# Gated attention with routed experts on one core: the second block's routing moved to PSUM, GpSimd's weight splits placed behind its normalisation, the first block's choice made one block earlier

## The chip, the core and the metric

The kernel runs on one core of a Trainium2 chip. The metric is the time of one execution on the device in microseconds; less is better. The profile names the engines: PE is TensorE (matrix products), PEld its weight loads, DVE is VectorE, ACT is ScalarE, POOL is GpSimd, SP is the engine that issues most of the transfers. SBUF is the on-chip memory; PSUM, eight banks of 512 float32 columns on each of 128 partitions, is where TensorE writes.

## The reference

Sizes: 1024 tokens of 128, 6404 context rows of 96, one attention head of 128; 8 experts with 512 hidden columns, of which each token uses two. All in float32.

```python
def attention(image_features, text_features):
    query = image_features @ Wq + bq
    key = text_features @ Wk + bk
    value = text_features @ Wv + bv
    weights = softmax(query @ key.T / sqrt(128))
    return weights @ value

def experts(input_emb):
    route_w = softmax(input_emb @ Wr + br)                 # 8 per token
    _, topk_idx = top_k(route_w, 2)
    mask = one_hot(topk_idx, 8).sum(-2)
    routed = route_w * mask
    routed = routed / routed.sum(axis=-1, keepdims=True)
    h = relu(einsum('bsd,edh->ebsh', input_emb, W1) + b1[:, None, None, :])
    expert_out = einsum('ebsh,ehd->ebsd', h, W2) + b2[:, None, None, :]
    return einsum('bse,ebsd->bsd', routed, expert_out)

x = x + tanh(g_xattn) * attention(layernorm(x), ctx)
x = x + tanh(g_ffn) * experts(layernorm(x))
```

## The kernel before

The 1024 tokens are 8 tiles of 128, taken in three blocks of 2, 3 and 3 tiles (`BLOCK_TILES`; in the code b = 0, 1, 2, in this text the first, second and third block). The 6404 context rows are 51 chunks of 128, taken two at a time: 26 units per block. Everything runs under one numbering of units, and each engine has its own program, written out by hand, in which every wait is a semaphore.

In unit i TensorE makes the scores of two chunks (`scores`, L1281 to L1283: three products, since a float32 factor is held as a rounded part `hi` and a rest `lo`), ScalarE takes their exponentials twice (`ex_hi`, rounded, L782; in place in PSUM, L783), VectorE subtracts one from the other (`ex_lo`, L1052), and two units later TensorE multiplies both by the context (`values`, L1303 to L1305). While the first and second block run, TensorE also makes the scores from which VectorE takes the next block's row maximum (L1217, L872).

What comes behind a block's attention runs beside the next block's units. `post(b, i)` on each engine holds the steps, and the tables `POST_FIRST`, `POST_PLACED` and `POST_LAST` name the unit of each step for the first, second and third block. For the second block, beside the third block's units: projection and residual in unit 3, statistics in 4, then GpSimd's `rstd` (L520), `norm` on VectorE in 5 (`scale`, L928, three tiles), their transposes on TensorE in 6 (L1193), logits in 7, comparisons in 8 and 9 that give each expert's `rank` in a token, the marks `chosen` and `both` in 9 (L980 to L982), and in 11 two products with `both` on TensorE (`count`, L1339, L1340) that count, for each expert, the tokens ahead. Units 11 to 13 make from these counts a slot for each pair of a token and one of its two experts.

The first two blocks' tokens (5 tiles, `PLACED`) are written by GpSimd into their slots in memory, sorted by expert: ten indirect stores (`place_rows`, L615), for which it waits for the slots (unit 12). SP fetches the slots back tile by tile (L478), and TensorE transposes the first in unit 23 (`turn_slots`, L1349). Behind the attention come 17 such slot tiles, each for one expert, and then the third block's tokens, for which all 8 experts are computed.

The experts' weights replace the context in SBUF, while the third block still runs: ScalarE rounds W1 and W2 of expert e (`round_first`, L760, in the units of `ROUND_1`; `round_second`, L764), and the rests are subtracted by GpSimd for the first four experts (`split_weights`, L605 and L608, 128x512 each) and by VectorE for the last four. GpSimd's program in this stretch is one list: `rstd` of the second block, the eight subtractions in order, each behind its rounding, the ten stores. SP's list of weight and bias loads waits for some of these subtractions.

On VectorE `step(...)` adds a wait behind an instruction for that instruction's own end, so that the next may read its output. `lg`, `rank`, `cmp_gt`, `cmp_eq`, `full`, `place` and the other tiles of the routing lie in SBUF. PSUM bank 4 holds, in the second block, scores for the third block's maximum; it is next used by the slot tiles.

Of the kernel before, what the change touches and what calls it, by code (L numbers as in the profile page):

```python
# [18 lines left out]

# [13 lines left out]
P = 128  # L33
# [23 lines left out]
                  rank=18, weights=20, pick=21, share=23)  # L57
POST_PLACED = dict(u_copy=2, project=3, gate=3, residual=3, stats=4, scale=5, turn=6, logits=7, shift=7, compare=8, exp=8,
# [22 lines left out]
def attention_experts(nc, x, ctx, g_xattn, g_ffn, wq, bq, wk, bk, wv, bv, w1, b1, w2, b2, wr, br, out):  # L81
# [15 lines left out]
    PLACED = FIRST_TILE[-1]  # L97
    SLOT_TILES = (TOP * PLACED * P + E * (P - 1)) // P
# [47 lines left out]
    with ExitStack() as stack:  # L146
# [122 lines left out]
        tiles_of = sb("tiles_of", [P, E])  # L269
        tiles_before = sb("tiles_before", [P, E, E])  # L270
        first_of = sb("first_of", [P, E])
        end_of = sb("end_of", [P, E])
# [3 lines left out]
        place = sb("place", [P, PLACED, E])  # L276
        picked_place = sb("picked_place", [P, TOP, PLACED, E])
        slot_f = sb("slot_f", [P, TOP, PLACED])
# [111 lines left out]
        XS_BANK = UB[1][:, 0:P]  # L390

# [109 lines left out]
        def _(pool):  # L501
# [115 lines left out]

            for e in range(PLACE_BEHIND):
                split_weights(e)
            pool.wait_ge(slots_ready, 1)  # L620
            pool.wait_ge(zeroes_in, 16)
            pool.wait_ge(norm_ready, 2 * NB - 2)
# [220 lines left out]
        def _(dve):  # L843
# [61 lines left out]
            def post(b, i):  # L905
# [33 lines left out]
                if step_at(b, i, "shift"):  # L939
                    dve.wait_ge(logits_ready, b + 1)  # L940
                    dve.wait_ge(w_consts_in, 8 * 16)
                    step(nc.vector.tensor_tensor(lg[:, ts, :], bank[:, 0:nt * E].rearrange("p (t e) -> p t e", e=E),
                                                 br_sb[:, :].unsqueeze(1).to_broadcast([P, nt, E]), ALU.add))
                    step(nc.vector.tensor_reduce(lmax[:, ts], lg[:, ts, :], AX.X, ALU.max))
                    nc.vector.tensor_tensor(ld[:, ts, :], lg[:, ts, :],
                                            lmax[:, ts].unsqueeze(2).to_broadcast([P, nt, E]),
                                            ALU.subtract).then_inc(soft_in, 1)
                if step_at(b, i, "compare"):

                    own = lg[:, ts, :].unsqueeze(3).to_broadcast([P, nt, E, E])  # L950
                    other = lg[:, ts, :].unsqueeze(2).to_broadcast([P, nt, E, E])
                    nc.vector.tensor_tensor(cmp_gt[:, 0:nt, :, :], other, own, ALU.is_gt)
                    step(nc.vector.tensor_tensor(cmp_eq[:, 0:nt, :, :], other, own, ALU.is_equal))
                if step_at(b, i, "rank"):
                    dve.wait_ge(earlier_ready, 1)
                    step(nc.vector.tensor_tensor(cmp_eq[:, 0:nt, :, :], cmp_eq[:, 0:nt, :, :],
                                                 earlier[:, :, :].unsqueeze(1).to_broadcast([P, nt, E, E]),
                                                 ALU.mult))
                    step(nc.vector.tensor_tensor(cmp_gt[:, 0:nt, :, :], cmp_gt[:, 0:nt, :, :],
                                                 cmp_eq[:, 0:nt, :, :], ALU.add))  # L960
                    step(nc.vector.tensor_reduce(rank[:, ts, :], cmp_gt[:, 0:nt, :, :], AX.X, ALU.add))
                if step_at(b, i, "weights"):
                    dve.wait_ge(exp_ready, b + 1)
                    step(nc.vector.tensor_reduce(esum[:, ts], le[:, ts, :], AX.X, ALU.add))
                    step(nc.vector.reciprocal(einv[:, ts], esum[:, ts]))
                    step(nc.vector.tensor_tensor(le[:, ts, :], le[:, ts, :],
                                                 einv[:, ts].unsqueeze(2).to_broadcast([P, nt, E]), ALU.mult))
                if step_at(b, i, "pick"):
                    step(nc.vector.scalar_tensor_tensor(out=picked[:, ts, :], in0=rank[:, ts, :], scalar=2.0,
# [8 lines left out]
                if step_at(b, i, "choose"):  # L978
                    placed = rank[:, 0:PLACED, :]
                    nc.vector.tensor_scalar(chosen[:, 0, :, :], placed, 0.0, None, ALU.is_equal)  # L980
                    nc.vector.tensor_scalar(chosen[:, 1, :, :], placed, 1.0, None, ALU.is_equal)
                    nc.vector.tensor_scalar(both[:, :, :], placed, float(TOP), None, ALU.is_lt).then_inc(chosen_ready, 1)  # L982
                if step_at(b, i, "offsets"):

                    dve.wait_ge(rows_counted, 1)
                    dve.wait_ge(tables_ready, 1)
# [5 lines left out]
                                                 full[:, :].unsqueeze(1).to_broadcast([P, E, PLACED]), ALU.is_gt))  # L992
                    step(nc.vector.tensor_reduce(tiles_of[:, :], filled[:, :, :], AX.X, ALU.add))
# [528 lines left out]
```

## Time and profile before

| | us |
|---|---|
| median of 3 runs | 296.7 (292.39, 296.70, 299.65) |
| profiled execution | 293.29 |
| its span | 291.5 |
| TensorE busy | 271.7 (93%) |
| VectorE busy | 220.1 (76%) |
| ScalarE busy | 187.7 (64%) |
| GpSimd busy | 98.9 (34%) |

The profile is of one execution; its times count from the start of the span. In it the second block's units run from about 74 to 138 us and the third block's from 138 to 206 us. A timeline row gives start and duration of one instruction, or of several that follow each other (xN), and in brackets how long its engine stood idle ahead of it and what ended that. A row of the chain of waits gives the work that the end of the program depends on; "issue" is time for which the profile shows no cause. A few per cent of the records of matrix products can be missing.

### The profile page before, as it was taken

What the parts mean: (1) busy time and instruction counts of PE and PEld (TensorE: products, weight loads), DVE (VectorE), ACT (ScalarE), POOL (GpSimd) and SP (SyncE); (2) the same over time, 40 slices, a digit from 0 to 9 for tenths busy, and PEclk for the clock granted to TensorE, in tenths of its full rate; (3) what the DMA queues carried; (4) which work ended last, traced back from release to release, by engine and by line L of the source; (5) the groups of instructions that cost most, each with busy time, mean ns of one, the idle gap of its engine ahead of it and who ended that gap; (6) DMA issues with size and microseconds to landing.
All of it is one profiled execution on the core that took longest, in us unless ns stands there. A gap on an engine that the chain in (4) does not pass through costs nothing.

```text
span 291.5 us, 5078 instructions
## 1 busy us (share of the span) xinstructions
PE 271.7 (93%) x1667; PEld 248.3 (85%) x1667; DVE 220.1 (76%) x421; ACT 187.7 (64%) x339; POOL 98.9 (34%) x136
## 2 busy tenths in 40 slices
PE   7888999999999999999995979989999999994995
PEld 7656899999999999998994979978998988993994
DVE  4796989998688888897366599756787796553695
ACT  2982665556566665657674768968456556965891
POOL 3797999200000300000006154740026434474220
PEclk9999999999999999999997999999999999999899
DMA  6600010694000000000002041253101012141112
GB/s 195 241 2 0 1 58 19 163 306 120 0 2 0 0 3 0 0 3 0 0 2 72 0 145 32 96 179 109 48 11 37 27 39 81 31 98 38 56 40 87
DMA packets 18485, 17.08 MB, mean 59 GB/s; under 512 B 2410, under 2 KB 14940, under 8 KB 18460
## 3 DMA queue, kind: packets, MB, share of 16 engines
q1 hardware_dynamic: 17372, 15.31, 17.1%
q0 software_dynamic: 640, 1.31, 1.5%
q8 instruction: 14, 0.23, 0.3%
q10 hardware_dynamic: 448, 0.14, 0.2%
q14 instruction: 11, 0.09, 0.1%
HBM read 13.34 MB, written 3.42 MB: 57 GB/s over the span
## 4 chain that ended last, share of the span: by engine, by line
PE 79%; DVE 11%; DMA 3%; ACT 2%; issue 2%; POOL 1%; SPq 1%; another core or an unknown queue 0%; DVEq 0%; ACTq 0%; POOLq 0%
PE ps L1303 8%; PE ps L1281 8%; PE ps L1305 8%; PE ps L1304 8%; PE ps L1282 8%; PE ps L1283 8%; PE ps L1217 6%; DVE pmax L872 5%; PE ps L1391 3%; PE ps L1418 2%; PE ps L1454 2%; DMA raw<-in_ctx_dram 2%; PE ps L1416 2%; PE ps L1455 2%; PE ps L1417 2%
## 5 line engine op out<-in xcount | busy, mean ns | idle before, releaser
L782 ACT ACTIVATE ex_hi<-ps 128x768 fp32r<-128x768 f32 (+1 forms) x78 | 57.0, 731 | 63.0 <-PE ps L1283 59.6
L1052 DVE TENSOR_TENSOR ex_lo<-ps,ex_hi 128x768 fp32r<-128x768 f32 (+1 forms) x78 | 66.4, 851 | 29.6 <-ACT ps L783 26.6
L872 DVE TENSOR_REDUCE pmax<-ps 128x1 f32<-128x512 f32 (+2 forms) x92 | 63.7, 731 | 7.5 <-PE ps L1217 6.2
L783 ACT ACTIVATE ps<-ps 128x768 f32<-128x768 f32 (+1 forms) x78 | 56.5, 725 | 0.0
L1281 PE MATMUL ps<-q_hi,ctxT_hi 97*128 97x384 f32 (+1 forms) x153 | 50.3, 329 | 1.3 <-DVE ex_lo L1052 1.3
L1303 PE MATMUL ps<-ex_hi,ctx_both 128*97 128x384 f32 (+1 forms) x153 | 50.2, 328 | 0.0
L1282 PE MATMUL ps<-q_lo,ctxT_hi 96*128 96x384 f32 (+1 forms) x153 | 49.2, 321 | 0.0
L1304 PE MATMUL ps<-ex_hi,ctx_both 128*96 128x384 f32 (+1 forms) x153 | 49.0, 320 | 0.0
L1305 PE MATMUL ps<-ex_lo,ctx_both 128*97 128x384 f32 (+1 forms) x153 | 49.0, 320 | 0.0
L1283 PE MATMUL ps<-q_hi,ctxT_lo 96*128 96x384 f32 (+1 forms) x153 | 48.7, 318 | 0.0
L520 POOL TENSOR_TENSOR rstd<-veps,minus_half 128x3 f32<-128x3 f32 (+1 forms) x6 | 5.0, 831 | 110.0 <-DVE veps L859 110.0
L1217 PE MATMUL ps<-ctxT_hi,q_hi 97*128 97x512 f32 (+1 forms) x104 | 35.0, 405 | 2.8 <-DVE pmax L872 2.3
L1281 PEld LDWEIGHTS ps<-q_hi,ctxT_hi 97*128 97x128 f32 x153 | 28.9, 189 | 3.7 <-DVE ex_lo L1052 2.6
L1282 PEld LDWEIGHTS ps<-q_lo,ctxT_hi 96*128 96x128 f32 x153 | 29.2, 191 | 0.1
L1283 PEld LDWEIGHTS ps<-q_hi,ctxT_lo 96*128 96x128 f32 x153 | 29.2, 191 | 0.0
L1138 DVE TENSOR_TENSOR ex_lo<-ps,ex_hi 128x384 fp32r<-128x384 f32 x32 | 17.8, 555 | 14.7 <-ACT ps L821 13.8
L1304 PEld LDWEIGHTS ps<-ex_hi,ctx_both 128*96 128x96 f32 x153 | 25.1, 164 | 3.7
L1303 PEld LDWEIGHTS ps<-ex_hi,ctx_both 128*97 128x97 f32 x153 | 25.1, 164 | 2.3 <-issue 0.4
L1305 PEld LDWEIGHTS ps<-ex_lo,ctx_both 128*97 128x97 f32 x153 | 25.0, 164 | 1.5
L820 ACT ACTIVATE ex_hi<-ps,cols 128x384 fp32r<-128x384 f32 x32 | 19.1, 598 | 6.9 <-PE ps L1418 6.5
L1217 PEld LDWEIGHTS ps<-ctxT_hi,q_hi 97*128 97x128 f32 x104 | 17.7, 189 | 6.5 <-DVE pmax L872 5.4
L637 POOL TENSOR_TENSOR shared<-shared 128x128 f32<-128x128 f32 x17 | 8.2, 485 | 31.7 <-ACT shared L810 31.7
(195 smaller groups left out, 517.8 us busy)
## 6 DMA issues: line engine op xcount, KB each, us to landing
raw<-in_ctx_dram SPq DMA_DIRECT2D x6, 384.0 KB, 6.7
w_raw<-in_L_ffn_W_dram SPq DMA_DIRECT2D x8, 256.0 KB, 3.7
raw<-in_L_ffn_W_dram SPq DMA_DIRECT2D x8, 256.0 KB, 5.8
raw<-in_L_ffn_b_dram SPq DMA_DIRECT2D x8, 256.0 KB
shared<-routing SPq DMA_DIRECT2D x8, 192.0 KB
x_slots<-shared SPq DMA_DIRECT2D x1, 1088.0 KB, 6.0
y_slots<-shared SPq DMA_DIRECT2D x17, 64.0 KB, 1.5
shared<-in_L_ffn_b_dram SPq DMA_DIRECT2D x1, 512.0 KB, 3.8
```

The lines of the kernel that those rows point to most:

```text
L782: nc.scalar.activation(ex_pair(ex_hi, u % P_RING, js, n), scores, ACT.Exp)
L783: nc.scalar.activation(scores, scores, ACT.Exp).then_inc(ex_ready, 1)
L820: nc.scalar.activation(hid(ex_hi, u), src, ACT.Relu, bias=cols[:, u:u + 1])
L872: nc.vector.tensor_reduce(pmax[:, FIRST_TILE[b] + t, place:place + 1], max_home(s)[:, 0:w], AX.X, ALU.max).then_inc(max_reduced, 1)
L1052: nc.vector.tensor_tensor(ex_pair(ex_lo, u % P_RING, js, n), whole, ex_pair(ex_hi, u % P_RING, js, n).bitcast(F32), ALU.subtract).then_inc ...
L1217: last = nc.tensor.matmul(max_home(s)[:, at:at + n], q_hi[:, ft * P:(ft + 1) * P], ctxT_hi[0:CA, key + at:key + at + n], start=True, stop= ...
L1281: nc.tensor.matmul(dst, ctxT_hi[0:CA, keys], q_hi[:, span(b)], start=True, stop=False)
L1282: nc.tensor.matmul(dst, ctxT_hi[0:C, keys], q_lo[:, span(b)], start=False, stop=False)
L1283: last = nc.tensor.matmul(dst, ctxT_lo[0:C, keys], q_hi[0:C, span(b)], start=False, stop=True)
L1303: nc.tensor.matmul(dst[0:CA, 0:n], ch[:, j, :], hi, start=(j == 0), stop=False)
L1304: nc.tensor.matmul(dst[0:C, 0:n], cl[:, j, :], hi, start=False, stop=False)
L1305: last = nc.tensor.matmul(dst[0:CA, 0:n], ch[:, j, :], lo, start=False, stop=(j == NC - 1))
```

## The change

Three things are done. GpSimd's wait for the normalised rows of the second block (`norm_ready`), which stood ahead of its ten stores, now stands ahead of its first weight subtraction. The second block's routing keeps one operand of its two-operand instructions, and the input of its `choose` step, in bank 4 of PSUM (`CHOICE`): `lg_p`, a second copy of the logits with their bias; `cmp_p` and `rank_p` in the place of `cmp_eq` and `rank`; `einv_p`, `full_p`, `tiles_of`, `place`, `slot_f` and `end_of`. For `full_p` there is a new step `limits`, a copy of `full` in unit 1. And the marks `chosen` and `both` of the first block's two tiles are made beside the second block's unit 19, so that in the third block's unit 9 only the second block's three tiles are left; TensorE's wait ahead of the counts becomes one for both.

```diff
 POST_FIRST = dict(u_copy=3, project=5, gate=5, residual=6, stats=7, turn=12, logits=14, shift=15, compare=16, exp=17,
-                  rank=18, weights=20, pick=21, share=23)
-POST_PLACED = dict(u_copy=2, ...
+                  rank=18, choose=19, weights=20, pick=21, share=23)
+POST_PLACED = dict(limits=1, u_copy=2, ...
+    PLACED_LAST = NB - 2
+        NB1 = BLOCK_TILES[PLACED_LAST]
+        CHOICE = ps[:, 4, :]
+        bounds = list(itertools.accumulate([NB1 * E, NB1 * E * E, NB1 * E, NB1, PLACED, E, PLACED * E, TOP * PLACED, E], initial=0))
+        lg_p = CHOICE[:, bounds[0]:bounds[1]].rearrange("p (t e) -> p t e", e=E)
...
# GpSimd
+            pool.wait_ge(norm_ready, 2 * NB - 2)
             for e in range(PLACE_BEHIND):
                 split_weights(e)
             pool.wait_ge(slots_ready, 1)
             pool.wait_ge(zeroes_in, 16)
-            pool.wait_ge(norm_ready, 2 * NB - 2)
             for t in range(PLACED):
                 place_rows(t)
# VectorE, post(b, i)
-                    step(nc.vector.tensor_tensor(lg[:, ts, :], bank[:, 0:nt * E].rearrange("p (t e) -> p t e", e=E),
-                                                 br_sb[:, :].unsqueeze(1).to_broadcast([P, nt, E]), ALU.add))
+                    if b == PLACED_LAST:
+                        from_ = lg_p
+                        nc.vector.tensor_tensor(lg_p, logits, bias, ALU.add)
+                    step(nc.vector.tensor_tensor(lg[:, ts, :], logits, bias, ALU.add))
...
-                    other = lg[:, ts, :].unsqueeze(2).to_broadcast([P, nt, E, E])
+                    other = (lg_p if b == PLACED_LAST else lg[:, ts, :]).unsqueeze(2).to_broadcast([P, nt, E, E])
                     nc.vector.tensor_tensor(cmp_gt[:, 0:nt, :, :], other, own, ALU.is_gt)
-                    step(nc.vector.tensor_tensor(cmp_eq[:, 0:nt, :, :], other, own, ALU.is_equal))
+                    equal = cmp_p if b == PLACED_LAST else cmp_eq[:, 0:nt, :, :]
+                    step(nc.vector.tensor_tensor(equal, other, own, ALU.is_equal))
...
-                    step(nc.vector.tensor_reduce(rank[:, ts, :], cmp_gt[:, 0:nt, :, :], AX.X, ALU.add))
+                    step(nc.vector.tensor_tensor(equal, equal, cmp_gt[:, 0:nt, :, :], ALU.add))
+                    step(nc.vector.tensor_reduce(rank_p if b == PLACED_LAST else rank[:, ts, :], equal, AX.X, ALU.add))
...
-                    placed = rank[:, 0:PLACED, :]
-                    nc.vector.tensor_scalar(chosen[:, 0, :, :], placed, 0.0, None, ALU.is_equal)
+                    placed = rank_p if b == PLACED_LAST else rank[:, ts, :]
+                    nc.vector.tensor_scalar(chosen[:, 0, ts, :], placed, 0.0, None, ALU.is_equal)
...
+                if step_at(b, i, "limits"):
+                    dve.wait_ge(tables_ready, 1)
+                    step(nc.vector.tensor_copy(full_p, full[:, :]))
# TensorE, post(b, i), "count"
-                    pe.wait_ge(chosen_ready, 1)
+                    pe.wait_ge(chosen_ready, PLACED_LAST + 1)
```

GpSimd's program from the second block's `rstd` (L520) to the ten stores (L615); semaphores in brackets. Before:

```order
L520 TENSOR_TENSOR rstd<-veps,minus_half 128x3 [waits var_ready]
L605 TENSOR_TENSOR ctxT_lo<-w_raw,ctxT_hi 128x512 [waits w1_hi_ready]
L608 TENSOR_TENSOR ctx_both<-w_raw,ctx_both 128x512 [waits w2_hi_ready]
L605 TENSOR_TENSOR ctxT_lo<-w_raw,ctxT_hi 128x512 [waits w1_hi_ready]
L608 TENSOR_TENSOR ctx_both<-w_raw,ctx_both 128x512 [waits w2_hi_ready]
L605 TENSOR_TENSOR ctxT_lo<-raw,ctxT_hi 128x512 [waits w1_hi_ready]
L608 TENSOR_TENSOR ctx_both<-raw,ctx_both 128x512 [waits w2_hi_ready]
L605 TENSOR_TENSOR ctxT_lo<-raw,ctxT_hi 128x512 [waits w1_hi_ready]
L608 TENSOR_TENSOR ctx_both<-raw,ctx_both 128x512 [waits w2_hi_ready]
L615 DMA x_slots<-norm,slot 2176x128 [waits norm_ready,zeroes_in,slots_ready]
L615 DMA x_slots<-norm,slot 2176x128 x9
```

And in the changed kernel, where these line numbers are 13 higher:

```order
L533 TENSOR_TENSOR rstd<-veps,minus_half 128x3 [waits var_ready]
L618 TENSOR_TENSOR ctxT_lo<-w_raw,ctxT_hi 128x512 [waits w1_hi_ready,norm_ready]
L621 TENSOR_TENSOR ctx_both<-w_raw,ctx_both 128x512 [waits w2_hi_ready]
L618 TENSOR_TENSOR ctxT_lo<-w_raw,ctxT_hi 128x512 [waits w1_hi_ready]
L621 TENSOR_TENSOR ctx_both<-w_raw,ctx_both 128x512 [waits w2_hi_ready]
L618 TENSOR_TENSOR ctxT_lo<-raw,ctxT_hi 128x512 [waits w1_hi_ready]
L621 TENSOR_TENSOR ctx_both<-raw,ctx_both 128x512 [waits w2_hi_ready]
L618 TENSOR_TENSOR ctxT_lo<-raw,ctxT_hi 128x512 [waits w1_hi_ready]
L621 TENSOR_TENSOR ctx_both<-raw,ctx_both 128x512 [waits w2_hi_ready]
L628 DMA x_slots<-norm,slot 2176x128 [waits zeroes_in,slots_ready]
L628 DMA x_slots<-norm,slot 2176x128 x9
```

The wait for `norm_ready` has moved from the first store to the first of the eight subtractions; nothing else in the list is different.

VectorE's program in the third block's units 8 and 9, from the comparisons to `both` (`ps` is PSUM: TensorE's banks and, in the changed kernel, `CHOICE`). Before:

```order
L952 TENSOR_TENSOR cmp_gt<-lg 128x192
L953 TENSOR_TENSOR cmp_eq<-lg 128x192
L1052 TENSOR_TENSOR ex_lo<-ps,ex_hi 128x768 [waits ex_used,ex_ready,dve_step]
L956 TENSOR_TENSOR cmp_eq<-cmp_eq,earlier 128x192 [waits earlier_ready]
L959 TENSOR_TENSOR cmp_gt<-cmp_gt,cmp_eq 128x192 [waits dve_step]
L961 TENSOR_REDUCE rank<-cmp_gt 128x24 [waits dve_step]
L980 TENSOR_SCALAR chosen<-rank 128x40 [waits dve_step]
L981 TENSOR_SCALAR chosen<-rank 128x40
L982 TENSOR_SCALAR both<-rank 128x40
```

And in the changed kernel:

```order
L971 TENSOR_TENSOR cmp_gt<-ps,lg 128x192
L973 TENSOR_TENSOR ps<-ps,lg 128x192
L1075 TENSOR_TENSOR ex_lo<-ps,ex_hi 128x768 [waits ex_used,ex_ready,dve_step]
L977 TENSOR_TENSOR ps<-ps,earlier 128x192 [waits earlier_ready]
L980 TENSOR_TENSOR ps<-ps,cmp_gt 128x192 [waits dve_step]
L981 TENSOR_REDUCE ps<-ps 128x24 [waits dve_step]
L1001 TENSOR_SCALAR chosen<-ps 128x24 [waits dve_step]
L1002 TENSOR_SCALAR chosen<-ps 128x24
L1003 TENSOR_SCALAR both<-ps 128x24
```

Each instruction now has one operand in `ps`, the last three have 24 columns instead of 40, and their order is the same.

VectorE's program in the second block's units 18 to 20, from the end of the first block's ranking. Before:

```order
L959 TENSOR_TENSOR cmp_gt<-cmp_gt,cmp_eq 128x128 [waits dve_step]
L961 TENSOR_REDUCE rank<-cmp_gt 128x16 [waits dve_step]
L872 TENSOR_REDUCE pmax<-ps 128x1 [waits max_scores,dve_step]
L872 TENSOR_REDUCE pmax<-ps 128x1 [waits max_scores]
L1052 TENSOR_TENSOR ex_lo<-ps,ex_hi 128x768 [waits ex_used,ex_ready]
L872 TENSOR_REDUCE pmax<-ps 128x1 [waits max_scores] x2
L1052 TENSOR_TENSOR ex_lo<-ps,ex_hi 128x768 [waits ex_used,ex_ready]
L964 TENSOR_REDUCE esum<-le 128x2 [waits exp_ready]
```

And in the changed kernel:

```order
L980 TENSOR_TENSOR cmp_eq<-cmp_eq,cmp_gt 128x128 [waits dve_step]
L981 TENSOR_REDUCE rank<-cmp_eq 128x16 [waits dve_step]
L886 TENSOR_REDUCE pmax<-ps 128x1 [waits max_scores,dve_step]
L886 TENSOR_REDUCE pmax<-ps 128x1 [waits max_scores]
L1075 TENSOR_TENSOR ex_lo<-ps,ex_hi 128x768 [waits ex_used,ex_ready]
L1001 TENSOR_SCALAR chosen<-rank 128x16
L1002 TENSOR_SCALAR chosen<-rank 128x16
L1003 TENSOR_SCALAR both<-rank 128x16
L886 TENSOR_REDUCE pmax<-ps 128x1 [waits max_scores] x2
L1075 TENSOR_TENSOR ex_lo<-ps,ex_hi 128x768 [waits ex_used,ex_ready]
L984 TENSOR_REDUCE esum<-le 128x2 [waits exp_ready]
```

Three instructions of 16 columns stand behind the `ex_lo` of unit 19, ahead of the two maxima of unit 20.

## Rows read from the trace of the kernel before

**Rows 1.** Busy time by stretch: length; PE, PEld, DVE, ACT, POOL; clock; DMA, GB/s

```profile
74.00:138.00 64.00, 64.00 (x364) 59.59 (x361) 52.83 (x92) 39.40 (x56) 2.32 (x3) 1.00 0.00 1
138.00:206.00 68.00, 61.15 (x339) 56.29 (x338) 46.50 (x91) 48.59 (x74) 22.06 (x19) 0.97 0.23 71
```

**Rows 2.** TensorE's waits: line, what it waited for: us in total, times, longest us

```profile
PE ps L1193 <- DVE norm L928: 3.3, 1, 3.3
...
PE ps L1339 <- DVE both L982: 1.5, 1, 1.5
```

**Rows 3.** Chain of waits, 152.9 to 157.9 us: start us, us, what

```profile
154.09 0.04 DVE norm L928
154.12 1.17 issue
155.29 1.57 DVE norm L928 x2
...
156.90 0.90 PE ps L1193 x3
```

**Rows 4.** Timeline of GpSimd, third block: start us, us, instruction, idle before it

```profile
154.01 1.27 POOL L605 TENSOR_TENSOR ctxT_lo<-w_raw,ctxT_hi 128x512 fp32r<-128x512 f32 x1
155.24 1.27 POOL L608 TENSOR_TENSOR ctx_both<-w_raw,ctx_both 128x512 fp32r<-128x512 f32 x1
158.91 1.28 POOL L605 TENSOR_TENSOR ctxT_lo<-w_raw,ctxT_hi 128x512 fp32r<-128x512 f32 x1 [2.41 <-ACT ctxT_hi L760]
...
170.05 1.27 POOL L608 TENSOR_TENSOR ctx_both<-raw,ctx_both 128x512 fp32r<-128x512 f32 x1 [0.82 <-ACT ctx_both L764]
```

**Rows 5.** Durations of L928, ns min/median/max; L918 on VectorE's timeline

```profile
L928 DVE TENSOR_SCALAR norm<-tok,mv,rstd x3: 335/1280/1298, 154.1 to 156.5; 128x128 f32<-128x128 f32 x3
...
149.35 0.87 DVE L918 SCALAR_TENSOR_TENSOR tok<-ps,gsum,tok 128x128 f32<-128x128 f32 x3
```

**Rows 6.** Durations of L952 and L956; VectorE's timeline in unit 9

```profile
L952 DVE TENSOR_TENSOR cmp_gt<-lg x3: 280/346/1320, 118.6 to 233.4; 128x192 f32<-128x192 f32 x2, 128x128 f32<-128x128 f32 x1
...
L956 DVE TENSOR_TENSOR cmp_eq<-cmp_eq,earlier x3: 281/507/810, 123.5 to 235.8; 128x192 f32<-128x192 f32 x2, 128x128 f32<-128x128 f32 x1
...
170.25 1.10 DVE L980 TENSOR_SCALAR chosen<-rank 128x40 f32<-128x40 f32 x1
...
171.36 0.17 DVE L982 TENSOR_SCALAR both<-rank 128x40 f32<-128x40 f32 x1
```

**Rows 7.** VectorE's timeline, PSUM operands; GpSimd's add beside L1088; all of L1088

```profile
163.38 0.17 DVE L942 TENSOR_TENSOR lg<-ps,br_sb 128x24 f32<-128x24 f32 x1
...
163.80 0.18 DVE L945 TENSOR_TENSOR ld<-lg,lmax 128x24 f32<-128x24 f32 x1
...
224.24 0.68 DVE L1088 TENSOR_TENSOR w_raw<-ps,raw 128x512 f32<-128x512 f32 x1
...
223.94 0.46 POOL L637 TENSOR_TENSOR shared<-shared 128x128 f32<-128x128 f32 x1 [0.98 <-ACT shared L810]
...
L1088 DVE TENSOR_TENSOR w_raw<-ps,raw x17: 680/691/693, 206.3 to 243.5; 128x512 f32<-128x512 f32 x17
```

**Rows 8.** Busy time and granted clock behind and around the two waits, columns as rows 1

```profile
156.90:160.00 3.10, 3.10 (x11) 2.90 (x12) 0.81 (x1) 1.00 (x2) 1.08 (x1) 0.52 0.61 169
...
169.90:171.60 1.70, 0.20 (x3) 0.01 (x1) 1.67 (x5) 1.54 (x4) 1.27 (x1) 1.00 0.11 33
```

**Rows 9.** VectorE's timeline ahead of unit 8; chain of waits ahead of unit 9

```profile
165.26 0.96 DVE L1052 TENSOR_TENSOR ex_lo<-ps,ex_hi 128x768 fp32r<-128x768 f32 x1 [1.28 <-ACT ps L783]
...
166.86 0.47 ACT ps L783
...
167.75 0.96 DVE ex_lo L1052
```

**Rows 10.** Timelines of SP's DMA queue and of TensorE: the first placed tile

```profile
197.35 1.28 SPq L478 DMA_DIRECT2D shared<-x_slots  x3
...
199.41 0.27 PE L1349 MATMUL ps<-ident,shared 128*128 128x128 f32 x1
```

## What the change should do to the time

> **What bounds the kernel now.** I read the table of busy time by stretch first [rows 1]. Through the second block of queries (74 to 138 us) TensorE never pauses, and VectorE is busy for 52.83 of those 64 us; through the third block (138 to 206 us), beside which the second block's routing runs, TensorE is busy for 61.15 of 68 us. A change off TensorE pays only where TensorE stands still, and 6.85 us of that lie in the stretch that this change touches. The list of TensorE's waits says for whom it waits [rows 2]: 3.3 us once for `norm` (L928), before the transposes of the second block's normalised rows (L1193, unit 6), and 1.5 us once for `both` (L982), before the two counting products (L1339, unit 11). Those two are what the edits can reach; what else is idle there waits for `ex_lo` or is small gaps, which no edited line feeds.
>
> The chain of waits shows what the 3.3 us consist of [rows 3]. VectorE's first `norm` has started at 154.09, but then 1.17 us pass for which the chain shows no cause, and the other two end only at 156.86. The GpSimd timeline fills the hole [rows 4]: at 154.01 it began the first subtraction that splits a weight tile, at 155.24 the second, 1.27 us each. The three `norm` instructions took 335, 1280 and 1298 ns [rows 5]: two lasted as long as a GpSimd subtraction, one did not. Three VectorE instructions of the same 128x128 size took 0.87 us together with GpSimd idle [rows 5]. The comparisons of units 8 to 10 show the same [rows 6]: `cmp_gt` (L952) takes 1320 ns here and 346 in the third block's routing, `cmp_eq` (L956) 810 against 507, and L980 1.10 us against 0.17 for L982 of the same shape; under L980 runs GpSimd's subtraction of 170.05 [rows 4]. All the lengthened instructions read SBUF alone. One that takes a PSUM operand isn't lengthened: L1088 (`ps` and `raw`) starts at 224.24, inside a GpSimd add of 223.94 to 224.40, and takes 0.68 us, no more than the 17 of its line usually do [rows 7].
>
> Last, the clock that TensorE is granted [rows 8]: 0.52, so near the 1.2 GHz level, from 156.9 to 160.0, right behind the wait of 3.3 us; around the wait of 1.5 us (169.9 to 171.6) it stays at 1.00, the 2.4 GHz level, as it does all through the second block [rows 1].
>
> **The change, part by part.** *GpSimd's splits wait for the normalised block.* The first subtraction now starts when the third `norm` has ended. The three should take 0.87 us, as L918 does [rows 5]: 154.09 to 154.96, instead of 156.86, 1.90 us earlier. TensorE's wait falls from 3.3 to about 1.45 us; what is left is the unchanged chain of statistics, `rstd` and `norm`. Saved: **1.9 us**. GpSimd's first split starts 0.95 us later than in this trace (154.96 for 154.01). Behind the first pair GpSimd stands idle from 156.51 to 158.91 [rows 4], which swallows it. SP's queue, where the weight loads of experts 6 and 7 and the bias loads wait for these splits, is late by as much once; those weights are rounded in units 17 and 20, eleven units and more later, at 68/26 = 2.6 us a unit [rows 1]. Without that cover it would cost 0.95 us.
>
> *The clock.* A wait of 1.45 us is nearest to the one of 1.50 us that cost no clock, and far from the 3.3 us that did; I take the former. The 3.10 us behind the long wait hold 3.10 x 0.52 = 1.6 us of work at the full level [rows 8]. Saved: **1.5 us**, the other end being 0.
>
> *The routing's operands in PSUM.* In unit 9 the holds of L956 (0.81 against 0.51) and L980 (1.10 against 0.17) come to 0.30 + 0.93 = 1.23 us, on the path to `both` [rows 6]. L952's hold one unit ahead is 0.97 us; about 0.4 of it reaches the path, since ScalarE releases the `ex_lo` of unit 9 at 167.33 and it starts at 167.75 [rows 9]. Together 1.6 us against the wait of 1.5: `both` should be there when TensorE comes to count. Saved: **1.5 us**, between 0 (PSUM operands don't free VectorE) and 1.5, since TensorE can't start earlier than it arrives. I take 1.5 by L1088 [rows 7]. The like holds behind unit 9 (L966, L1009) have no TensorE wait behind them and give nothing. The price of a PSUM operand: L942 (PSUM and SBUF) took 0.17 us and L945 (SBUF alone) 0.18 for the same 24 elements [rows 7], so nothing, and no gain either. A PSUM output of VectorE at this size isn't shown; I take nothing, and as the other end 0.17 us, the price of one more such instruction, for each of about 24 that touch PSUM newly.
>
> The Trainium skill speaks against this edit: VectorE: DVE Perf Modes, section on the TRN2 errata, charges a PSUM source 62 cycles more than an SBUF one, by estimate 65 ns at its 0.96 GHz. By that the eight instructions up to `both` would lose 0.5 us, and the sum below would be 0.4 us smaller. L942 against L945 does not bear it out here.
>
> *Added instructions.* The second sum with the bias (`lg_p`) and the copy of `full` in unit 1 cost 0.17 us each (L942), in units where VectorE waits for ScalarE (1.28 us ahead of unit 8's `ex_lo`) [rows 7, 9]. The first block's three choosing instructions go into the second block's unit 19: 3 x 0.17 = 0.5 us at most [rows 6], under the 11 us that VectorE has free there while TensorE never waits [rows 1]. Uncovered they would cost 0.5 us once.
>
> *What is late next.* After its last split GpSimd issues ten indirect stores; SP then fetches the first placed tile at 197.35 and TensorE turns it at 199.41 in unit 23 [rows 10]: 2.1 us for issue and landing, hardly any slack. But the last split hangs on ScalarE's unit 13, behind all of the saved time, and the slots are ready ahead of it. So this chain moves with TensorE and costs nothing.
>
> Sum: 1.9 + 1.5 + 1.5 = 4.9 us. The profiled execution took 293.29 us (a span of 291.5 and 1.8 around it), so it would take 288.4. It lies 3.4 us under the median of the runs shown, 296.7; with it four times are known (292.39, 293.29, 296.70, 299.65), with a middle of 295.0. Less 4.9 that is 290.1, and I predict **290 us**.
>
> **The rivals.**
> *The clock falls all the same* behind the remaining 1.45 us: 3.4 us saved, 291.6. For it: a wait stays at the same place. Against: 1.5 us cost no clock [rows 8].
> *A PSUM operand does not free VectorE* from GpSimd's subtractions, so the edit does not do what it should: the count wait stays, 3.4 us saved, 291.6. For it: L1088 met a GpSimd add of only 0.46 us. Against: it started inside that add and was not held [rows 7].
> *The placed rows take the gain back.* If slots or splits come no earlier, TensorE waits in unit 23 for a tile that still comes at 199.4, and up to all 4.9 us are gone: 295. For it: hardly any slack [rows 10]. Against: each release of that chain lies behind the saved time.
> *Slower than before.* If each of the 24 instructions of units 7 to 13 that newly touch PSUM takes 0.2 us more and TensorE waits for all of it, that is 4.8 us and cancels the gain; from there it is slower, at 0.4 us each 295 + 4.7 = 300. For it: unit 12 has seven in a row ahead of the next `ex_lo`. Against: L942 took no more than L945 [rows 7].
>
> **How the numbers follow.** The forecast 0.58; the clock 0.14; the PSUM operand 0.11; the placed rows 0.11; slower 0.06. For the range: the least known time less the gain is 292.4 - 4.9 = 287.5, and 1 us under it for gaps that close too, 286.5; at the high end 294, above the first two rivals and near the largest time less the gain, 299.65 - 4.9 = 294.75; rivals three and four lie beyond. Two per cent, about what a measurement of this kernel can tell from no change, is 5.9 us. The sum is 1.7% and executions scatter by over 1%, so faster by over 2% is half of the forecast, 0.29; within 2% is 0.63; slower 0.08, the last rival and scatter.
>
> **What would show it.** Three `norm` of under 0.4 us with GpSimd's first split behind the third; TensorE's wait there near 1.45 us and a granted clock of 1.00 behind it; L952, L956 and L980 at their short durations although GpSimd's subtractions still run under them; no TensorE wait at the counting products. I am wrong if the clock falls again, if an instruction that writes PSUM lasts visibly longer, or if TensorE stands at the first placed tile in unit 23 for as much as it gained.

## The result, and the profile after

| | median, us | lowest to highest | executions |
|---|---|---|---|
| before | 299.86 | 292.39 to 300.57 | 10 |
| after | 290.04 | 288.50 to 291.33 | 10 |

The ratio after to before is 0.982 [0.975, 0.989]. The medians stand further apart, at 9.8 us or 3.3%. On another chip, beside the last experiments below, the ratio was 0.968 [0.963, 0.973], with medians of 298.72 and 288.66. The two ratios differ by which executions of the kernel before are counted: the first takes the three of ten near its fastest, the second agrees with the mean of all eleven, and by the two near the fastest there it would be 0.982 too. The sum of the prediction, 4.9 of 293.29 us, is a ratio of 0.983: it fits the quickest executions of the kernel before, and is half of the distance between the medians. The profiled execution after took 288.49 us (span 286.7, mean granted clock 0.985); the one before, 293.29 with a clock of 0.988, was one of the quickest of its kernel.

TensorE's waits in the third block of queries after the change, answering to [rows 2]:

```profile
PE ps L1216 <- DVE norm L942: 1.4, 1, 1.4
PE ps L1304 <- DVE ex_lo L1075: 0.6, 1, 0.6
PE ps L1372 <- DMA shared<-x_slots: 0.3, 1, 0.3
```

The wait for `norm` fell from 3.3 to 1.4 us, and the counting products no longer appear. Busy time and clock by stretch, columns as in [rows 1]; the third line lies behind the remaining wait, as the first line of [rows 8] did:

```profile
74.00:138.00 64.00, 64.00 (x363) 59.71 (x362) 53.05 (x95) 39.45 (x55) 2.32 (x3) 1.00 0.00 1
138.00:206.00 68.00, 65.54 (x381) 60.53 (x380) 45.61 (x104) 51.34 (x81) 22.82 (x21) 1.00 0.25 73
153.50:156.00 2.50, 1.99 (x13) 1.94 (x14) 1.42 (x3) 1.62 (x3) 1.96 (x2) 1.00 0.00 0
```

TensorE works 65.54 of the 68 us where it worked 61.15, at the full level; in the changed kernel the third block ends some 5 us sooner, so the last microseconds of this stretch already belong to the slot tiles. VectorE's timeline, where [rows 5] and [rows 6] had the long instructions:

```profile
153.10 0.86 DVE L942 TENSOR_SCALAR norm<-tok,mv,rstd 128x128 f32<-128x128 f32 x3
...
161.85 0.35 DVE L971 TENSOR_TENSOR cmp_gt<-ps,lg 128x192 f32<-128x192 f32 x1
162.12 0.36 DVE L973 TENSOR_TENSOR ps<-ps,lg 128x192 f32<-128x192 f32 x1
...
164.01 0.35 DVE L977 TENSOR_TENSOR ps<-ps,earlier 128x192 f32<-128x192 f32 x1
164.40 0.37 DVE L980 TENSOR_TENSOR ps<-ps,cmp_gt 128x192 f32<-128x192 f32 x1
```

And GpSimd's timeline beside it:

```profile
154.04 1.29 POOL L618 TENSOR_TENSOR ctxT_lo<-w_raw,ctxT_hi 128x512 fp32r<-128x512 f32 x1 [0.97 <-DVE norm L942]
...
161.66 1.29 POOL L621 TENSOR_TENSOR ctx_both<-w_raw,ctx_both 128x512 fp32r<-128x512 f32 x1 [3.85 <-ACT ctx_both L778]
163.65 1.29 POOL L618 TENSOR_TENSOR ctxT_lo<-raw,ctxT_hi 128x512 fp32r<-128x512 f32 x1 [0.70 <-ACT ctxT_hi L774]
```

Three `norm` now take 0.86 us instead of the 2.77 from 154.09 to 156.86 [rows 3], and GpSimd starts behind them. L971 and L973 run wholly inside the subtraction of 161.66 to 162.95, L977 and L980 inside that of 163.65 to 164.94, and none is held; before, the first comparison took 1320 ns [rows 6]. The Trainium skill (SBUF — State Buffer, section on the two separate sides) says that VectorE and GpSimd share a port pair as an exclusive lock, that an instruction with two SBUF inputs needs it against a GpSimd instruction that reads SBUF, and that the loser waits. These rows agree: with one input in PSUM the same comparison takes 0.35 us under a subtraction.

So both mechanisms worked as foreseen, and yet the medians moved by twice the sum. What the rest is, the experiments ask.

### The profile page after: what moved, and what is told of

The parts are those of the page before. It is cut to its first block, busy times and chain, and to the rows that moved or that the text cites. A ratio compares the mean times of both kernels' runs of the same rounds, so it can differ in the third digit from the quotient of the medians.

```text
span 286.7 us, 5083 instructions
## 1 busy us (share of the span) xinstructions
PE 270.4 (94%) x1667; PEld 247.3 (86%) x1667; DVE 215.4 (75%) x426; ACT 187.7 (65%) x339; POOL 98.8 (34%) x136
## 4 chain that ended last, share of the span: by engine, by line
PE 54%; issue 23%; DVE 10%; POOL 6%; DMA 4%; ACT 2%; SPq 0%; POOLq 0%; another core or an unknown queue 0%; DVEq 0%; ACTq 0%
DVE pmax L886 5%; PE ps L1240 4%; PE ps L1326 4%; PE ps L1327 4%; PE ps L1328 4%; PE ps L1304 4%; PE ps L1305 4%; PE ps L1306 4%; POOL x_slots L628 3%; PE ps L1441 3%; PE ps L1414 3%; PE ps L1477 2%; PE ps L1439 2%; PE ps L1440 2%; PE ps L1478 2%
```

## The experiments

Three theories stood against each other. **Clock:** TensorE loses more time to its clock behind these waits than the one profiled execution showed, and the change takes that away with the waits. **Another part:** some edit saves time of its own (the early choice, GpSimd's later splits). **Sampling:** the medians merely met different executions, and the gain is 4.9 us. In the table at the end of this section, the full-level time is an execution's span times its mean granted clock, and what is lost to the clock is the remainder; a low clock while TensorE stands counts as lost too, so the split is an estimate.

**Each half alone.** `e1_wait_only` is the kernel before with only GpSimd's wait moved:

```diff
+            pool.wait_ge(norm_ready, 2 * NB - 2)
             for e in range(PLACE_BEHIND):
                 split_weights(e)
             pool.wait_ge(slots_ready, 1)
             pool.wait_ge(zeroes_in, 16)
-            pool.wait_ge(norm_ready, 2 * NB - 2)
```

> The kernel before with one edit: GpSimd's wait for the normalised block stands ahead of its first split; the routing stays in SBUF and the first block's choice stays in the third block's unit 9. My theory: the wait at unit 6 falls from 3.3 to about 1.4 us and the clock behind it stays at 1.00, so 1.9 + 1.5 = 3.4 us less than the kernel before (290 in a profile against 293.3); the wait at the counting products stays near 1.5 us. Rival (the long wait also makes most executions of the kernel before slow, since its known times reach from 292 to 300.6 and those of the changed kernel only from 288.5 to 291.3): then this kernel's times are as narrow as the changed kernel's, and its median lies some 7 us or more under that of the kernel before. Second rival (the clock falls all the same): 1.9 us less.

293.94 us (290.42 to 294.75) against 298.84 before on that chip, a ratio of 0.985 [0.979, 0.992]. The wait fell by 1.9 us; the median fell by 4.9, more than the 3.4 expected. The profile of its quickest execution, the waits first, then the stretches around the counting products:

```profile
PE ps L1339 <- DVE both L982: 1.5, 1, 1.5
PE ps L1193 <- DVE norm L928: 1.4, 1, 1.4
```

```profile
165.00:170.00 5.00, 3.50 (x18) 3.07 (x18) 4.79 (x11) 3.05 (x5) 2.83 (x3) 0.87 0.53 147
170.00:172.00 2.00, 2.00 (x8) 1.92 (x7) 1.71 (x5) 0.24 (x1) 0.00 (x0) 0.50 0.29 107
172.00:175.00 3.00, 3.00 (x19) 2.87 (x18) 1.53 (x5) 2.69 (x5) 0.00 (x0) 0.98 0.00 0
```

Behind the count wait of 1.5 us the clock now falls to 0.50, the 1.2 GHz level, where [rows 8] had 1.00 around the same wait. So this wait can cost clock, against the prediction's step that it costs none.

`e2_wait_back` is the changed kernel with that wait put back at the stores, so the PSUM operands and the early choice alone (the diff above, reversed).

> The changed kernel with GpSimd's wait back ahead of the stores, so that the splits run into the second block's normalisation; the routing stays in PSUM and the choice stays early. My theory: the wait at unit 6 is 3.3 us again with a granted clock near 0.52 for 3 us behind it, the wait at the counting products is gone: 1.5 us less than the kernel before, 3.4 us more than the changed kernel. Rival (the long wait is what spreads the times): times reach up to 298 as those of the kernel before do. Second rival (it is the wait at the counting products that spreads them): times stay within 3 us of each other.

295.56 us (290.93 to 297.64), ratio 0.987 [0.979, 0.994]: no count wait, and 3.3 us at unit 6 again, with half clock behind it:

```profile
156.00:158.00 2.00, 2.00 (x8) 1.83 (x9) 0.73 (x1) 1.00 (x2) 0.06 (x1) 0.50 0.71 182
158.00:160.00 2.00, 2.00 (x13) 1.96 (x11) 0.00 (x0) 0.10 (x1) 1.21 (x1) 0.82 0.27 80
```

The median is 3.3 us under before, for a wait of 1.5. Each half moved more than its wait, and 4.9 + 3.3 = 8.2 us come near the 9.8 of both, which were measured apart from these two.

`e3_sbuf_again` is the changed kernel with the routing's buffers back in SBUF, early choice and GpSimd's wait kept:

```diff
-        lg_p = CHOICE[:, bounds[0]:bounds[1]].rearrange("p (t e) -> p t e", e=E)
-        cmp_p = CHOICE[:, bounds[1]:bounds[2]].rearrange("p (t e f) -> p t e f", e=E, f=E)
+        lg_p = lg[:, tiles(PLACED_LAST), :]
+        cmp_p = cmp_eq[:, 0:NB1, :, :]
...
-                        nc.vector.tensor_tensor(lg_p, logits, bias, ALU.add)
```

> The changed kernel with all the routing operands back in SBUF (no second copy of the logits); GpSimd's wait and the early choice stay. My theory: VectorE's comparisons and choose are held by GpSimd's subtractions again (about 0.3 to 0.9 us each for cmp_gt, the product with earlier, the first choose, le), the wait at the counting products is back at 1.2 to 1.5 us, and the time is 1.2 to 1.5 us above the changed kernel. Rival (the early choice, not PSUM, removed the wait): no wait at the counting products, same time as the changed kernel.

292.77 us (290.00 to 294.05), ratio 0.981 [0.974, 0.989]. The count wait is back at 1.5 us, with half clock behind it in the profile:

```profile
PE ps L1361 <- DVE both L1002: 1.5, 1, 1.5
```

```profile
170.00:172.00 2.00, 2.00 (x8) 1.89 (x7) 1.89 (x5) 0.55 (x1) 0.00 (x0) 0.50 0.36 133
172.00:175.00 3.00, 3.00 (x17) 2.81 (x16) 1.81 (x6) 2.24 (x5) 0.00 (x0) 0.86 0.00 0
```

So the PSUM operands remove the wait, and nothing else of the change does. The early choice by itself isn't seen: `e3` and `e1`, which differ by it and the copy of `full`, are 1.2 us apart with ranges that overlap.

**The wait without its cause.** `e4_norm_late` is the changed kernel with three idle reductions on VectorE ahead of `norm`. They read PSUM, GpSimd holds nothing, and only TensorE's wait grows.

```diff
+                    for k in range(3):
+                        nc.vector.tensor_reduce(filler[:, k:k + 1], ps[:, 5, :], AX.X, ALU.max)
```

> The changed kernel with three reductions of a PSUM bank (128x512 to 128x1, about 0.62 us each) put on VectorE ahead of the three norm instructions, which nobody reads: a wait at unit 6 as long as before, without any hold by GpSimd. My theory: the wait is 3.2 to 3.3 us, the granted clock behind it near 0.5 for about 3 us, the time 1.9 + 1.5 = 3.4 us above the changed kernel. Rival (the clock fell because GpSimd and VectorE worked on the same memory, not because TensorE stood still): the clock stays at 1.00 and the time is 1.9 us above. Rival on the spread (a long wait at unit 6 spreads the times): times reach up to 296 or more.

293.57 us (290.46 to 297.04), ratio 0.977 [0.966, 0.987]. Waits, VectorE's timeline and the stretches behind:

```profile
PE ps L1219 <- DVE norm L945: 3.0, 1, 3.0
```

```profile
155.41 1.87 DVE L941 TENSOR_REDUCE filler<-ps 128x1 f32<-128x512 f32 x3
157.20 0.85 DVE L945 TENSOR_SCALAR norm<-tok,mv,rstd 128x128 f32<-128x128 f32 x3
```

```profile
158.00:160.00 2.00, 1.90 (x7) 1.78 (x8) 0.91 (x2) 0.96 (x2) 1.87 (x2) 0.50 0.00 0
160.00:162.00 2.00, 2.00 (x11) 1.92 (x11) 0.00 (x0) 0.04 (x1) 1.88 (x2) 0.78 0.18 18
```

In these four us 2 x 0.50 + 2 x 0.22 = 1.4 us are lost, as in the two stretches of `e2`, and the full-level time is that of `e2` too (table below). So the stall costs clock without any hold by GpSimd. The rivals on the spread came true in `e2` and `e4`: with the long wait executions reach 297.64 and 297.04 us, without it (`e1`) 294.75. With two reductions (`e4`'s loop with `range(2)`) the wait is 2.5 us:

> The changed kernel with two of the idle reductions ahead of norm instead of three: a wait at unit 6 of about 2.4 us, between the 1.4 us that cost no clock and the 3.0 us of the variant with three. My theory (what a wait costs in clock grows with its length and differs between executions): times between those of the changed kernel and of the variant with three, mean clocks from 0.988 down to about 0.970. Rival (any wait of 1.5 us or more brings the same fall): mean clocks and the spread as in the variant with three, the time lower by 0.6 us only.

292.36 us (291.83 to 293.92), beside 302.00 for before on that chip, ratio 0.977 [0.971, 0.982]; the clock fell to 0.50 in 158 to 160 us.

**What a usual execution of before looks like.** The kernel before, unchanged, was profiled twice more on a chip whose median for it was 302.00 us.

> The kernel before, unchanged, for another look at its trace: its mean granted clock in the executions so far goes from 0.957 to 0.988, and times from 292.4 to 300.8 us. My theory (the clock is what differs between them): in an execution near 299 us TensorE's own waits in the third block are the same 3.3 and 1.5 us, and the granted clock is near 0.5 behind both, and for longer than the 3.1 us of the first profile; span times mean clock is again near 287. Rival (other waits differ): a wait of some us at another place, with the clock as in the first profile.

> The kernel before, unchanged, a second look, as executions differ: the same expectation as for the look ahead of it. If the wait at the counting products costs clock in one look and not in the other, the loss there is one that comes and goes between executions.

298.61 and 304.21 us, with mean clocks of 0.970 and 0.955. The second (`f2`), by its waits and by stretches of the third block:

```profile
PE ps L1193 <- DVE norm L928: 3.3, 1, 3.3
PE ps L1281 <- DVE ex_lo L1052: 1.9, 1, 1.9
PE ps L1339 <- DVE both L982: 1.5, 1, 1.5
```

```profile
155.00:160.00 5.00, 1.89 (x7) 1.77 (x8) 3.83 (x5) 2.27 (x4) 2.72 (x3) 0.69 0.25 65
160.00:165.00 5.00, 5.00 (x19) 4.80 (x19) 0.56 (x1) 1.57 (x3) 1.28 (x1) 0.50 0.14 40
165.00:170.00 5.00, 5.00 (x25) 4.80 (x24) 1.63 (x5) 2.33 (x5) 0.10 (x1) 0.78 0.00 0
170.00:175.00 5.00, 4.04 (x23) 3.46 (x21) 4.86 (x8) 4.79 (x8) 3.46 (x3) 1.00 0.36 105
175.00:180.00 5.00, 4.45 (x20) 4.22 (x21) 4.52 (x12) 2.03 (x4) 1.57 (x2) 0.74 0.33 110
180.00:185.00 5.00, 5.00 (x28) 4.78 (x27) 3.76 (x10) 4.01 (x7) 0.82 (x1) 0.92 0.00 0
```

The two waits are as long as in [rows 2], to the tenth. But behind unit 6 the clock stays low until about 167 us: 5 x 0.31 + 5 x 0.50 + 5 x 0.22 = 5.1 us are lost, where [rows 8] had 1.5. Behind the count wait another 5 x 0.26 + 5 x 0.08 = 1.7 us are lost, where [rows 8] had none. In `f1` the clock was 0.70 from 160 to 165 us, 1.00 around the count wait, and low in two more stretches:

```profile
20.00:40.00 20.00, 18.07 (x103) 15.11 (x104) 14.12 (x29) 8.52 (x18) 16.00 (x15) 0.83 0.01 1
...
200.00:206.00 6.00, 5.95 (x25) 5.60 (x26) 3.73 (x7) 3.93 (x7) 0.00 (x0) 0.72 0.47 135
```

The stretch from 20 to 40 us lies in the first block, ahead of every edited line. The one from 200 us follows a third wait of TensorE, which ended at 200.05:

```profile
PE ps L1281 <- DVE ex_lo L1052: 2.0, 1, 2.0
```

This wait for `ex_lo` was 1.3 us in the first profile, with no fall of the clock behind it, and 1.9 us in `f2`, with a fall from about 204 us; after the change it is 0.6 us. The next table puts each loss of clock in its place, as the sum over stretches of 2 us in each trace; it counts a low clock at the end of a wait in, hence 1.7 us here for the 1.5 of [rows 8].

| profiled execution | 20 to 30 us | behind unit 6 | behind the count | behind the wait for `ex_lo` | from 250 us on | all, us |
|---|---|---|---|---|---|---|
| before, 293.29 us | 0 | 1.7 | 0 | 0 | 1.7 | 3.4 |
| before, 298.61 (`f1`) | 3.4 | 1.7 | 0 | 1.7 | 2.1 | 8.9 |
| before, 304.21 (`f2`) | 1.7 | 5.1 | 1.7 | 1.7 | 3.4 | 13.6 |
| after, 288.49 | 0 | 0 | 0 | 0 | 4.2 | 4.2 |

So of the kernel before's loss 1.7, 3.4 and 8.5 us lie behind the three waits that the change shortens or removes, and 1.7 to 5.5 us at places that it does not touch; the changed kernel loses its 4.2 us at the end alone. The waits at unit 6 and at the count repeat from one execution to the next; what the clock takes behind them does not. That is a large part of the scatter of the kernel before, though not all of it.

**No wait at unit 6.** The changed kernel with the sums and the scale of the second block a unit earlier:

```diff
-POST_PLACED = dict(limits=1, u_copy=2, project=3, gate=3, residual=3, stats=4, scale=5, turn=6, logits=7, shift=7, compare=8, exp=8,
+POST_PLACED = dict(limits=1, u_copy=2, project=3, gate=3, residual=3, stats=3, scale=4, turn=6, logits=7, shift=7, compare=8, exp=8,
```

> The changed kernel with two numbers of its table changed: the second block's statistics in unit 3 instead of 4, its norm in unit 4 instead of 5. My theory: norm ends about 1.6 us earlier, at or ahead of the end of unit 6's scores, so the 1.4 us wait that is left at unit 6 goes to 0 to 0.2 us; ex_lo of unit 4 comes some 0.5 us later, which TensorE feels by 0.2 us at most: 1.2 us less than the changed kernel. Rival (VectorE becomes the wait): TensorE waits for ex_lo in units 5 to 7 as much as it gained, same time as the changed kernel.

288.36 us (287.87 to 288.51), ratio 0.961 [0.956, 0.966]; the wait of 1.4 us is gone. Four last kernels then ran side by side on one more chip: the changed kernel (`g1`), this version again (`g2`), this version with the buffers in SBUF as in `e3` (`g3`), and the kernel before with nothing but the two numbers `stats=3, scale=4` (`g4`).

> The changed kernel once more, beside the other three and the kernel before on one chip. Theory (its two waits gone, and with them the stretches of half clock behind them): 288.5 to 291.3 us as in its first ten runs, with mean clocks of 0.979 to 0.988, while the kernel before runs at 0.95 to 0.975 and 297 to 304, so that the gap of medians is 8 to 12 us. Rival (the sum of the prediction, the clock worth 1.5 us in all): a gap of 5 us.

> The changed kernel with the second block's sums and scale set one unit earlier each (stats=3, scale=4). The one wait that the changed kernel keeps in units 6 to 30 of the second block, 1.4 us for the normalised rows, then has a unit more to be covered by. Theory: a stall that is removed comes off the time in full, so 287.9 to 288.5 us as in its six runs on another chip, 1 to 2 us under the changed kernel in its median. Rival (that chip was a fast one for this kernel, or the stall is only passed on): within 0.5 us of it.

> The kernel of the row before with the routing's work buffers back in SBUF: no wait at unit 6, the wait for the placed rows' counts (1.5 us) alone is back. It prices that wait with its clock. Theory (the count wait lets the clock fall in most executions, as it did in the profile with the buffers in SBUF and a 1.4 us wait at unit 6): 2.5 to 4 us over the row before, mean clocks spread from 0.973 to 0.988. Rival (the prediction's step: the count wait costs its own 1.5 us and no clock): 1.3 to 1.7 us over it, clocks 0.98 to 0.988.

> The kernel before with nothing but the second block's sums and scale a unit earlier each: GpSimd still splits between the reciprocal root and the normalisation, the routing is still in SBUF. Theory: the norm still takes 2.8 us per row tile on VectorE while GpSimd holds the port, but the units now cover a unit more of it, about 2 us, so the wait at unit 6 is 1 to 1.5 us in place of 3.3 and the clock falls less; the count wait of 1.5 us stays. 292.5 to 295 us, as the kernel with the GpSimd wait alone moved (293.9). Rival (GpSimd's hold moves along with the earlier root and nothing is covered): 298 to 302, as before.

`g1`: 288.66 us (288.08 to 289.93), 10.1 under before. The prediction's 4.9 us is too small on this chip too, and this **Sampling** does not allow. The 49 timed executions of the kernel before, on four sets of runs, took 292.39 us or more, and two of them less than 295; the 16 of the changed kernel took 291.33 or less. So it is the rare quick execution of the kernel before that lies about 4.9 us above the changed kernel, and the usual one lies 10 above. `g2`: 288.15 us (286.01 to 288.64), ratio 0.963 [0.958, 0.969] against 0.968 [0.963, 0.973] of `g1`. The expected gain of 1 to 2 us missed, and the rival fits: half a microsecond in the medians, intervals that overlap. Whether the 1.4 us are passed on was not pursued.

`g3`: 290.32 us (288.63 to 291.24), 2.2 us over `g2`. This prices the count wait alone: its 1.5 us, and 0.8 us more of a wait for `ex_lo`, in the rows below, with no loss of clock (medians of 0.985 both). The expectation of 2.5 to 4 us missed, and here the prediction's step held. `g3`, in the third block:

```profile
191.05 0.45 PE L1303 MATMUL ps<-q_hi,ctxT_hi 97*128 97x384 f32 x1 [1.36 <-DVE ex_lo L1074]
```

`g2`:

```profile
192.48 0.45 PE L1304 MATMUL ps<-q_hi,ctxT_hi 97*128 97x384 f32 x1 [0.54 <-DVE ex_lo L1075]
```

`g4`: 292.90 us (292.05 to 293.99), ratio 0.982 [0.977, 0.987]. Two numbers in the kernel before bring 5.8 us in the medians, as expected: the wait at unit 6 is 1.6 us for 3.3, though the three `norm` still take 2.79 us. Here the clock fell behind unit 6 in the profile, and not behind the count wait:

```profile
PE ps L1193 <- DVE norm L928: 1.6, 1, 1.6
PE ps L1339 <- DVE both L982: 1.5, 1, 1.5
```

```profile
156.00:158.00 2.00, 2.00 (x8) 1.84 (x7) 0.49 (x1) 0.75 (x2) 1.17 (x1) 0.50 0.67 220
...
165.00:170.00 5.00, 3.51 (x22) 2.96 (x20) 4.86 (x10) 4.76 (x8) 2.84 (x3) 1.00 0.38 105
170.00:172.00 2.00, 2.00 (x14) 1.93 (x14) 1.90 (x5) 0.23 (x1) 1.28 (x1) 1.00 0.70 168
```

All kernels of the experiments, waits from their profiles, the other columns medians over their executions; the first chip here is that of `e1` to `e4`:

| kernel | waits: unit 6, count | us | mean clock | full-level time, us | lost to the clock, us |
|---|---|---|---|---|---|
| before, first chip | 3.3, 1.5 | 298.84 | 0.965 | 286.2 | 10.4 |
| `e1` | 1.4, 1.5 | 293.94 | 0.977 | 284.9 | 6.7 |
| `e2` | 3.3, none | 295.56 | 0.971 | 284.5 | 8.5 |
| `e3` | 1.4, 1.5 | 292.77 | 0.980 | 285.2 | 5.7 |
| `e4` | 3.0, none | 293.57 | 0.975 | 284.8 | 7.3 |
| before, second chip | 3.3, 1.5 | 302.00 | 0.960 | 287.6 | 12.0 |
| `f5` | 2.5, none | 292.36 | 0.982 | 285.1 | 5.2 |
| `f3` | none, none | 288.36 | 0.986 | 282.4 | 3.9 |
| before, third chip | 3.3, 1.5 | 298.72 | 0.963 | 286.3 | 11.0 |
| `g4` | 1.6, 1.5 | 292.90 | 0.982 | 285.6 | 5.2 |
| `g3` | none, 1.5 | 290.32 | 0.985 | 284.0 | 4.3 |
| `g1`, the change | 1.4, none | 288.66 | 0.985 | 282.8 | 4.3 |
| `g2` | none, none | 288.15 | 0.985 | 281.7 | 4.3 |

On the third chip the change's 10.1 us are 286.3 - 282.8 = 3.5 of work and waits, and 11.0 - 4.3 = 6.7 of clock. The full-level part is near what the prediction gave the two waits, 1.9 + 1.5 = 3.4. The rest is the clock, and most of it goes with the long wait: `g4`, which shortens that wait to 1.6 us and leaves the count wait, loses 11.0 - 5.2 = 5.8 us less. On the first chip the same step (`e1`) is worth 10.4 - 6.7 = 3.7, and the count wait alone (`e2`) 10.4 - 8.5 = 1.9. And the kernels without the count wait lose more the longer they stand at unit 6, though on three chips: 3.9 and 4.3 us without a wait there, 4.3 at 1.4, 5.2 at 2.5, 7.3 at 3.0 and 8.5 at 3.3. **Clock** stands, and **Another part** isn't needed beside it. But this is shown by medians. The profiles of `g4`, `e2`, `e4` and `f5` each have about 1.7 us of loss behind unit 6, as the first profile of the kernel before and `f1` have, and only `f2` has more; most of them are of quick executions. Where the usual execution loses the rest, and how often behind which of the three waits, these few profiles don't show.

## Why the prediction was right and wrong, step by step

- **The splits behind `norm`, 1.9 us:** right. The three `norm` went from 2.77 to 0.86 us, and TensorE's wait from 3.3 to 1.4 (foreseen: 1.45).
- **The clock, 1.5 us: this step failed.** The prediction read what the waits cost in clock from [rows 8], one execution with a mean clock of 0.988, of a kernel that runs at medians of 0.960 to 0.965 on three chips. Behind the long wait 1.5 us fits five of the six profiles with a wait of 2.5 to 3.3 us there, but it was 5.1 us in the execution of 304.21. The count wait was taken to cost no clock; it costs 1.7 us in `f2`, `e1` and `e3`, and none in the other four profiles that have it. The wait for `ex_lo`, put at nothing as one that no edited line feeds, costs 1.7 us of clock in `f1` and `f2`. In the medians the term is 6.7 us on the third chip, not 1.5.
- **The base:** wrong by the same error. The prediction worked down from the 293.29 us of that execution and from 295.0, the middle of four known times; the median of ten is 299.86. The base was 4.9 us too low and the gain 4.9 us too small, so that 290.04 stands beside a forecast of 290 by two errors that cancel, which is luck. Against the quickest executions of the kernel before the sum holds (0.982 beside 0.983). What was wrong is the size of the change in the usual execution and the chance of 0.63 given to less than 2%: it rested on the scatter of over 1% being the same on both sides, while a large part of the scatter was a cost that the waits brought about. After the change the executions lie within 288.50 to 291.33.
- **PSUM operands free VectorE, 1.5 us:** right, by `e2`, `e3` and the rows under GpSimd's subtractions. A PSUM output, whose price was not shown, costs next to nothing: L973 with one took 356 ns, L971 with a PSUM input and an SBUF output 347, and the third block's L971 of the same size, SBUF alone, 349. The hold of L956 was larger than the prediction read: it took the 507 ns of the third block for the free length, but L977, the same product with a PSUM operand, took 0.35 us. The Trainium skill's charge of 62 cycles for a PSUM source (VectorE: DVE Perf Modes, the TRN2 errata) does not show in these 347 against 349 ns, and the measurement decides.
- **Nothing to gain behind unit 9:** not quite. TensorE's wait for `ex_lo` near 191 us was 1.36 us with the buffers in SBUF (`g3`) and is 0.54 with them in PSUM (`g2`); it was 1.3 to 2.0 us in the kernel before. The prediction had put it among the waits that no edited line feeds. Which instruction passes this on wasn't followed.
- **Added instructions and the chain of the placed rows:** right. TensorE still works all 64 us of the second block, and only 0.3 us of a wait for the placed tile is new.
- **The rivals:** the clock that falls all the same behind the remaining wait isn't seen in the changed kernel's two profiles, though `g4` shows that it can behind 1.6 us. The other three did not come.

## What to carry to other kernels

When executions of one kernel scatter by more than the change is meant to bring, look at the mean granted clock beside each time before choosing a base: on the third chip span times clock of the kernel before agreed within 1.1% where its times spread by 2.5%, so most of the scatter was clock, and a change that removes stalls can remove a part of it. A stall of TensorE of some 3 us, in otherwise dense work, is worth more than its length; here 3.3 us cut to 1.4 or 1.6 brought 4.9 (`e1`) and 5.8 us (`g4`) in the medians. Where VectorE and GpSimd meet, an operand in a spare PSUM bank takes VectorE's instruction out of GpSimd's way at no price that shows.

## What the runs showed of the hardware that was not expected

The same kernel with the same waits loses between 3.5 us (span 291.5, clock 0.988) and 13.6 us (span 302.5, clock 0.955) to TensorE's clock. Behind the six profiled waits of 2.5 to 3.3 us at unit 6 (the kernel before three times, `e2`, `e4`, `f5`) the clock fell each time. Of twelve waits of 1.4 to 1.6 us at unit 6 or at the count, in nine profiles, it fell behind four: `f2`, `e1` and `e3` at the count, `g4` at unit 6. Behind the wait for `ex_lo` it fell in the two profiles where that was 1.9 to 2.0 us, and in none of the four where it was 1.3 to 1.4 us (`before`, `e1`, `g3`, `g4`). Behind these waits a fall cost about 1.7 us each time but one, the 5.1 us of `f2`. What decides whether the clock falls was not found. Nor was it found why the first block ran low from 20 to 30 us in six of the fourteen profiles, with and without the change (`f1`, `f2`, `e4`, `f3`, `f5`, `g2`), where the others had 1.00, so a part of what the medians put down to the long wait may lie there.
